# Windowed attention with group norm: PSUM as one ring of four bank pairs, and fixed engine orders over three tiles

### What does this kernel compute?

```python
def _L0_conv_ref(x, Wq, Wkv, Wo, bo, pos_emb):
    x = jnp.roll(x, shift=(-4, -4), axis=(1, 2))
    x_inp = x.reshape(nw, L, c)                    # nw = 2304 windows, L = 64 tokens, c = 64
    q = x_inp @ Wq
    kv = x_inp @ Wkv
    k, v = jnp.split(kv, 2, axis=-1)
    q = q.reshape(nw, HEADS, L, DH) * SCALE        # 8 heads of 64
    k = k.reshape(nw, HEADS, L, DH)
    v = v.reshape(nw, HEADS, L, DH)
    sim = jnp.einsum('bhid,bhjd->bhij', q, k) + pos_emb
    attn = jax.nn.softmax(sim, axis=-1)
    out = jnp.einsum('bhij,bhjd->bhid', attn, v)
    out = out.reshape(nw, L, HEADS * DH)
    out = out @ Wo + bo
    ...
    return jnp.roll(out, shift=(4, 4), axis=(1, 2))

x = x + _L0_conv_ref(_gn(x), Wq, Wkv, Wo, bo, pos_emb)   # _gn: group norm, 32 groups
```

### Which lines change?

The eight banks become one ring of four pairs, and the scores (`s`) and transposes (`t`) take their pairs in it, in the order in which TensorE fills them. A pair is given back bank by bank: every reader counts each bank, and the transposes count each half as filled. The weighting of a tile stands three tiles behind the scores in TensorE's order, where it stood two behind. Each engine has a written-out order over the three tiles of a step; the last part of k goes to ScalarE, the normalisation of x stands first in DVE's step where it stood in its second tile, and the maxima and sums of neighbouring tiles alternate.

```diff
@@ -49,50 +49,53 @@
 SET_TOK = TILES * L
 SIDE = WIN * SET_TOK
 STEP_X = 2 * SIDE
-PAIRS = 2
+PAIRS = 4
 V_PIECES = WIN * SLICES
 V_FLYING = 4
 CORNERS = ((0, 0), (1, 1), (0, 1), (1, 0))
 
...
 def ring_uses(steps):
 
-    uses = [(kind, 0, n) for kind, n in PROJECTIONS]
-    for turn in range(TILES * steps + TILES):
-        parts = parts_ahead(turn, steps)
-        uses += parts[0:1]
-        if 0 <= turn - BEHIND < TILES * steps:
-            uses.append(("o", turn - BEHIND))
-        uses += parts[1:2]
-        if output_step(turn, steps) is not None:
-            uses.append(("out", output_step(turn, steps)))
-        uses += parts[2:]
-    return {use: number for number, use in enumerate(uses)}
+    uses = [(kind, 0, n) for kind, n in AHEAD]
+
+    def parts(step, first, last):
+        if step + 1 < steps:
+            uses.extend((kind, step + 1, n) for kind, n in AHEAD[first:last])
+
+    def tile(kind, slot):
+        if 0 <= slot < TILES * steps:
+            uses.append((kind, slot))
+
+    for step in range(steps + 1):
+        slot = TILES * step
+        parts(step, 0, 1)
+        tile("s", slot)
+        parts(step, 1, 2)
+        tile("o", slot - 3)
+        parts(step, 2, 3)
+        tile("t", slot - 2)
+
+        parts(step, 3, 4)
+        tile("s", slot + 1)
+        parts(step, 4, 5)
+        tile("o", slot - 2)
+        parts(step, 5, 6)
+        tile("t", slot - 1)
+        parts(step, 6, 8)
+
+        tile("s", slot + 2)
+        tile("o", slot - 1)
+        parts(step, 8, 11)
+        tile("t", slot)
+        if step >= 1:
+            uses.append(("out", step - 1))
+    fills = itertools.accumulate(2 if use[0] == "t" else 1 for use in uses)
+    return {use: number for number, use in enumerate(uses)}, dict(zip(uses, fills))
...
         def free_of(use):
             return ring_free[use_of[use] % PAIRS]
 
-        def wait_filled(eng, use):
-
-            wait(eng, ring_filled, use_of[use] + 1)
+        def wait_filled(eng, use, but=0):
+
+            wait(eng, ring_filled, fills_of[use] - but)
 
         def wait_banks(eng, use):
 
-            wait(eng, free_of(use), use_of[use] // PAIRS)
-
-        def wait_read(eng, use):
-
-            wait(eng, free_of(use), use_of[use] // PAIRS + 1)
+            wait(eng, free_of(use), 2 * (use_of[use] // PAIRS))
+
+        def wait_read(eng, use, banks=2):
+
+            wait(eng, free_of(use), 2 * (use_of[use] // PAIRS) + banks)
 
         def wait_turned(eng, steps):
...
-            for turn in turns:
-                half_sums(turn - 1, 1)
-                probabilities(turn - 1, 0)
-                probabilities(turn - 1, 1)
-                below_max(turn, 0)
-                below_max(turn, 1)
+            for step in range(STEPS + 1):
+                slot = TILES * step
+                half_sums(slot - 1, 1)
+                below_max(slot, 0)
+                below_max(slot, 1)
+                probabilities(slot - 1, 0)
+                probabilities(slot - 1, 1)
+
+                half_sums(slot, 1)
+                below_max(slot + 1, 0)
+                below_max(slot + 1, 1)
+                probabilities(slot, 0)
+                probabilities(slot, 1)
+
+                half_sums(slot + 1, 1)
+                below_max(slot + 2, 0)
+                below_max(slot + 2, 1)
+                probabilities(slot + 1, 0)
...
-            def transposed(slot, half):
-                if not is_slot(slot):
-                    return
-                wait(act, pt_filled, of_pair(slot, half))
+            def read_pt(slot, half):
+
+                if not is_slot(slot):
+                    return
+                use = ("t", slot)
+                wait_filled(act, use, 1 - half)
                 if slot >= 1:
                     wait_filled(act, ("o", slot - 1))
-                nc.scalar.activation(pt_sb[:, half * HALF:(half + 1) * HALF, :], pt_ps[half][:, :, :],
-                                     ACT.Copy).then_inc(pt_made, 1)
+                nc.scalar.activation(pt_sb[:, half * HALF:(half + 1) * HALF, :],
+                                     banks_of(use)[half][:, :].rearrange("p (h i) -> p h i", h=HALF),
+                                     ACT.Copy).then_inc(free_of(use), 1)
...
-            for turn in turns:
-                exps(turn - 1, 0)
-                transposed(turn - BEHIND, 0)
-                exps(turn - 1, 1)
-                transposed(turn - BEHIND, 1)
-                read_part(part_ahead(turn, 0))
-                read_o(turn - BEHIND)
-                for which in range(1, 5):
-                    read_part(part_ahead(turn, which))
+                    nc.scalar.activation(o_sb[:, step % 2, :, w, tile].rearrange("p s h t -> p h s t"),
+                                         banks_of(use)[w][:, :].rearrange("p (h s t) -> p h s t", h=HEADS, s=SLICES),
+                                         ACT.Copy).then_inc(free_of(use), 1)
+
+            for step in range(STEPS + 1):
+                slot = TILES * step
+                exps(slot - 1, 0)
+                read_pt(slot - 3, 0)
+                read_pt(slot - 3, 1)
+                read_v(part_ahead(step, 0))
+                exps(slot - 1, 1)
+                read_v(part_ahead(step, 1))
+                read_o(slot - 3)
+                read_q(part_ahead(step, 2))
+
+                read_pt(slot - 2, 0)
+                read_pt(slot - 2, 1)
+                exps(slot, 0)
+                exps(slot, 1)
+                read_v(part_ahead(step, 4))
+                read_o(slot - 2)
+                read_q(part_ahead(step, 5))
+
+                read_pt(slot - 1, 0)
+                read_pt(slot - 1, 1)
+                exps(slot + 1, 0)
+                read_o(slot - 1)
+                exps(slot + 1, 1)
+                read_q(part_ahead(step, 8))
+                read_q(part_ahead(step, 9))
...
             def normalise_x(step):
+                if step >= STEPS:
+                    return
                 wait(dve, xin_loaded[step % XBUF], 32 * (step // XBUF + 1))
                 if step >= 2:
-                    wait_filled(dve, (PROJECTIONS[-1][0], step - 2, PROJECTIONS[-1][1]))
+                    wait_filled(dve, ("k", step - 2, LAST_PART["k"]))
...
-            for turn in turns:
-                step, tile = divmod(turn, TILES)
-                sums(turn - 1, 0)
-                sums(turn - 1, 1)
-                inverses(turn - 1)
-                read_part(part_ahead(turn, 0))
-                add_positions(turn, 0)
-                add_positions(turn, 1)
-                read_part(part_ahead(turn, 1))
-                maxima(turn, 0)
-                maxima(turn, 1)
-                finish(output_step(turn, STEPS))
-                if tile == 1 and step + 2 < STEPS:
-                    normalise_x(step + 2)
-                for which in range(2, 5):
-                    read_part(part_ahead(turn, which))
+                        in1=res[:, step % RESBUF, st], op0=ALU.add, op1=ALU.add).then_inc(free_of(use), 1)
+
+            for step in range(STEPS + 1):
+                slot = TILES * step
+                normalise_x(step + 2)
+                add_positions(slot, 0)
+                add_positions(slot, 1)
+                maxima(slot, 0)
+                sums(slot - 1, 0)
+                maxima(slot, 1)
+                sums(slot - 1, 1)
+                inverses(slot - 1)
+
+                read_k(part_ahead(step, 3))
+                add_positions(slot + 1, 0)
+                add_positions(slot + 1, 1)
+                sums(slot, 0)
+                maxima(slot + 1, 0)
+                maxima(slot + 1, 1)
+                sums(slot, 1)
+                inverses(slot)
+                read_k(part_ahead(step, 6))
+
+                read_k(part_ahead(step, 7))
+                add_positions(slot + 2, 0)
+                add_positions(slot + 2, 1)
+                sums(slot + 1, 0)
+                maxima(slot + 2, 0)
+                maxima(slot + 2, 1)
+                sums(slot + 1, 1)
+                inverses(slot + 1)
+                finish(step - 1)
...
             def scores(slot):
                 if not is_slot(slot):
                     return
                 step, tile = divmod(slot, TILES)
+                use = ("s", slot)
                 if tile == 0:
-                    wait_read(pe, ("q", step, LAST_PART["q"]))
-                    wait_read(pe, ("k", step, LAST_PART["k"]))
-                wait(pe, s_added, of_pair(slot - 1, 1))
+                    wait_read(pe, ("q", step, 3))
+                    wait_read(pe, ("k", step, 2))
+                    wait_read(pe, ("k", step, 3))
+                wait_banks(pe, use)
                 for h in range(HEADS):
                     for w, st in CORNERS:
                         r = slice(w * DH, (w + 1) * DH)
-                        last = mm(s_ps[w][st * L:(st + 1) * L, h, :], q_sb[r, step % 2, st, tile, h, :],
```

(169 more changed lines are left out.)

21 lines of the change are left out of this document (10 added, 11 removed).

### Where does the old version spend its time?

One profiled execution on the slowest core, in us unless ns is written; L12 is line 12 of the kernel. 1 busy time (PEld: TensorE's weight loads), 2 busy tenths in 40 slices (PEclk: granted clock), 3 DMA queues, 4 the chain that ended last, 5 costly groups with the idle time before them and its releaser, 6 DMA issues.

```text
span 651.1 us, 33172 instructions; the slowest of 8 cores (644.8 to 651.1 us)
## 1 busy us (share of the span) xinstructions
PE 540.0 (83%) x14696; PEld 402.8 (62%) x14696; DVE 419.8 (64%) x812; ACT 391.8 (60%) x773; POOL 353.7 (54%) x366
## 2 busy tenths in 40 slices
PE   0038789999989999899989999988899689998875
PEld 0014566766766676576676677676576566775764
DVE  3754776766876676576676677677476465775650
ACT  0025487676667667567657767657467376666542
POOL 0000666656755756656665666666466456655761
PEclk9999999999999999999999999999899899999986
DMA  8962565655555556565563556555546455563530
GB/s 231 320 206 50 94 113 100 113 113 116 78 110 123 83 105 96 94 119 110 85 126 91 88 116 113 117 79 106 115 60 98 95 83 112 84 91 95 72 55 14
DMA packets 45903, 69.51 MB, mean 107 GB/s; under 512 B 6208, under 2 KB 43072, under 8 KB 45760
## 3 DMA queue, kind: packets, MB, share of 16 engines
q1 hardware_dynamic: 44064, 66.08, 54.0%
q10 hardware_dynamic: 1696, 1.31, 0.8%
HBM read 24.90 MB, written 4.72 MB: 45 GB/s over the span
## 4 chain that ended last, share of the span: by engine, by line
issue 49%; POOL 38%; DMA 5%; PE 4%; ACT 1%; DVE 1%; POOLq 1%; SPq 0%; ACTq 0%; DVEq 0%
POOL e_in L329 18%; POOL probs L347 12%; POOL e_half L339 8%; DMA k_sb<-x_ch 5%; PE ring L588 1%; ACT v_tok L394 1%; DVE stats L460 1%; PE ring L675 1%; PE ring L573 1%; PE ring L599 1%; POOLq L207 0%; SPq L285 0%; PE pt_ps L640 0%; PE ring L658 0%; ACT e_sb L412 0%
## 5 line engine op out<-in xcount | busy, mean ns | idle before, releaser
L329 POOL TENSOR_TENSOR e_in<-s_pos,row_max 128x512 f32<-128x512 f32 x144 | 154.2, 1092 | 105.4 <-DVE row_max L515 105.3
L599 PE MATMUL ring<-xn,w_qkv 64*64 64x192 f32 x3072 | 167.2, 333 | 21.9 <-ACT o_sb L432 10.2
L347 POOL TENSOR_TENSOR probs<-e_sb,row_inv 128x512 f32<-128x512 f32 x144 | 147.2, 1044 | 59.1 <-DVE row_inv L532 59.1
L599 PEld LDWEIGHTS ring<-xn,w_qkv 64*64 64x64 f32 x3072 | 102.2, 133 | 88.0 <-ACT o_sb L432 38.5
L496 DVE COPY k_sb<-ring 128x384 f32<-128x384 f32 x192 | 97.4, 548 | 87.8 <-PE ring L599 87.7
L412 ACT ACTIVATE e_sb<-e_in 128x512 f32<-128x512 f32 x144 | 90.7, 631 | 86.2 <-POOL e_in L329 86.1
L339 POOL TENSOR_TENSOR e_half<-e_sb 128x256 f32<-128x256 f32 x72 | 52.5, 730 | 119.0 <-ACT e_sb L412 119.0
L432 ACT ACTIVATE o_sb<-ring 128x512 f32<-128x512 f32 x144 | 78.2, 595 | 61.0 <-PE ring L658 60.3
L385 ACT ACTIVATE q_sb<-ring 128x384 f32<-128x384 f32 x192 | 84.0, 495 | 30.7 <-PE ring L599 30.3
L658 PE MATMUL ring<-pt_sb,v_sb 64*64 64x64 f32 x4608 | 88.2, 221 | 14.1 <-issue 10.1
L420 ACT ACTIVATE pt_sb<-pt_ps 128x512 f32<-128x512 f32 x144 | 85.2, 592 | 15.4 <-PE pt_ps L640 15.2
(11 more groups left out here) (32 smaller groups left out, 230.5 us busy)
## 6 DMA issues: line engine op xcount, KB each, us to landing
v_sb<-v_tok SPq DMA_DIRECT2D x384, 96.0 KB
k_sb<-x_ch SPq DMA_DIRECT2D x18, 512.0 KB, 9.0
x_in<-x_steps SPq DMA_DIRECT2D x48, 192.0 KB, 5.3
res<-x_out SPq DMA_DIRECT2D x24, 192.0 KB, 5.0
out<-y_sb SPq DMA_DIRECT2D x24, 192.0 KB, 4.1
w_qkv<-wkv ACTq DMA_DIRECT2D x2, 256.0 KB, 10.5
w_qkv<-wq ACTq DMA_DIRECT2D x2, 128.0 KB, 8.9
pos_raw<-pos ACTq DMA_DIRECT2D x2, 128.0 KB, 7.5
```

The costliest lines, as they stand in the source:

```text
L329: pool.tensor_tensor(e_in[:, w], s_pos[:, w], row_max[:, w, :, None].broadcast_to([P, HEADS, L]), ALU.subtract).then_inc(sub_made, 1)
L347: pool.tensor_tensor(probs[:, par, :, w, :], e_sb[:, par, w], row_inv[:, par, w, :, None].broadcast_to([P, HEADS, L]), ALU.mult).then_inc( ...
L599: last = mm(banks_of(use)[st][w * DH:(w + 1) * DH, i * SET_TOK:(i + 1) * SET_TOK], w_qkv[r, col:col + DH], xn[r, step % 2, w * SET_TOK:(w ...
```

### How fast was the old version?

| | before |
|---|---|
| median of 3 runs | 659.38 us (650.41 to 666.0) |
| profiled execution | 652.86 us |
| its span, slowest core | 651.1 us (cores 644.8 to 651.1) |
| granted clock of the cores | 0.979 to 0.987 |
| PE busy | 540.0 us (83%) |
| PE weight loads busy | 402.8 us (62%) |
| DVE busy | 419.8 us (64%) |
| ACT busy | 391.8 us (60%) |
| POOL busy | 353.7 us (54%) |

### What was predicted before the run?

TensorE was taken to bound the steady part, busy 22.53 of 24 us. A 28.3 us loop against 24.2 adds 82 us in 20 steps, others give back 5: 659 + 82 - 5 = 736 us, range 698 to 768.

### Faster or slower?

Slower: a run takes 17.8% more time than it did.

| | before | changed |
|---|---|---|
| median, slowest core | 662.69 us (4 runs) | 772.42 us (4 runs, 769.9 to 788.49) |
| profiled execution | 652.86 us | 769.9 us |
| its span | 651.1 us | 768.1 us |
| granted clock of the cores | 0.979 to 0.987 | 0.889 to 0.904 |

The changed kernel takes 1.178 times as long (95% interval 1.158 to 1.198).

The account below looks back on a forecast made before the run.

Parts of the forecast that it names:

- a loop longer than the 24.2 us step: From weighting to weighting through SyncE, DVE and TensorE: 28.3 us, 4.1 us more a step in 20 steps, 82 us.
- 12 us of slack: Before the change, x landed near 368.4 and its normalisation came near 381, so 12 us to spare.
- the length of the loop: Eight DMAs 9.4, landing 5.1, normalisation 1.03, position sums 1.22, TensorE 11.2, handovers 0.4: 28.3 us.
- The first term: TensorE from the transposes to the weighting two tiles on: seven groups of about 1.1 and four of 0.88, 11.2 us.
- the falling clock: A clock that falls in TensorE's wait, named with landing times as making the range; given no size of its own.
- The second term: The x load's landing after the turning DMAs: 5.1 us in the sum, 3.4 to 7.1 for the range.
- The eight DMAs: DMAs on SyncE's queue that turn v after a step's last weighting: 9.4 us of the sum.
- the case without the loop: The load lands before DVE asks and the four pairs remove most gaps: 633 us; faster by over 2% had 0.10.
- TensorE's visible gaps: Gaps in TensorE's step, at most about 1.5 us; the case of 633 us removes 1.1 us in 24 steps.
- The busy time of 22.5 in 24 us: TensorE in the steady part, taken as the bound: busy 22.53 of 24 us at a granted clock of 1.00.

### Why the prediction had the loop right and its length too short

**What was right.** The forecast was slower, with 736 us as the likeliest and 698 to 768 as the range; the kernel took 772.4, so the range missed by 4 us. It named the cause beforehand: the second half of an x load stands in SyncE's queue behind eight of the DMAs that turn v, these wait for the weighting of a step's last tile, and the change moves that weighting later and the normalisation of x to the head of DVE's in-order step, so that weighting, DMAs, load, normalisation, position sums and TensorE's next weighting close into a loop longer than the 24.2 us step. This is the main cause of the measured outcome: in the changed kernel DVE waited 180 us for x in 21 steps and the period was 30.2 us; with the normalisation alone moved back to the second tile the wait was 7.4 us, the period 22.1 us and the time 649.6 us beside 663.3 before. With the load alone issued ahead of the turning DMAs it was 648.2 us.

**That both moves are needed** is shown. The prediction had 12 us of slack, a weighting some 4 us later and a normalisation some 16 us earlier. The late weighting without the early normalisation is the 649.6 us kernel, with next to no wait. The kernel before with only the normalisation moved to the head waited 3.3 us a step for x and took 667.9 beside 663.3 us. Both together waited over 8 us a step.

**The step that failed: the length of the loop, in two terms of its sum.** The prediction gave the loop 28.3 us, and it measured 30.2. The first term is TensorE's. It was priced with 11.2 us from rows at full clock, which with the two DVE instructions and the handovers made 13.9 us from the normalisation to the next turning DMAs. Measured are 15.1 us on average over 17 rounds. Each time round TensorE idles some 6 us, and in 17 of 18 rounds it then runs at a granted clock of 0.50 (1.2 GHz) for some microseconds: transposes 1.94 us and not 1.09, a part of k 1.56 and not 0.88, scores 1.93 and not 1.11. The prediction gave the falling clock to the upper end of its range and put no term in the sum. On one chip, products on a quarter of the array in that wait brought the stretch from 15.1 to 13.5 us, the period from 30.2 to 28.6 and the time from 784.4 to 757.1 us, with the DMAs and the landing unchanged.

The second term is the landing of x, priced with 5.1 us and measured with 5.9. The 5.1 us were the median of 21 x loads in the kernel before, first and second halves together. The loads that the loop waits for are those issued right behind eight turning DMAs, and on core 0 these already landed 5.6 us after their issue there (average of 20, 4.2 to 6.7), the others 4.5 us (average of 19). The eight DMAs took 9.1 us and not 9.4. Together the loop is 1.9 us longer a round, 38 us over 20 steps, and 736 + 38 = 774. That the kernel with the products came to 28.6 us, near the predicted 28.3, is in part chance: its landing was 6.1 us, and the other two terms were each 0.3 us under the sum's.

The Trainium skill's page TensorE: Matmul & The Clock Gate, section "HAM oscillation — how this bites in real kernels", tells of a loop whose wait for a DMA makes every round start at half rate. The trace agrees in 17 of 18 rounds, with 0.50 granted at or just behind the transposes, as after the 6.14 us wait; with the products in the wait the clock stayed at 1.00 in 11 of 19.

**The alternative that was undervalued.** For the case without the loop the prediction counted only TensorE's visible gaps, 1.1 us a step, and came to 633 us. Where the clock stayed up the kernel with the normalisation moved back ran at 22.1 us a step, 2.1 us less than before, and its cores took 575 to 600 us. The busy time of 22.5 in 24 us was that of one window, where seven windows average 22.2, and it overstated TensorE's work: a group of 64 products shows 1.11 us, but its end is modelled, and the next can start 0.93 us after its start (351.77 and 352.70 in the kernel before). The same 14,696 products show 540.0 us busy in the kernel before and 515.8 us on core 0 of that kernel, 1.0 us a step less, at mean clocks of 0.984 and 0.991. The 1.1 us read from the gaps were half of what was gained. On the slowest core most of this gain is not seen, as the other die ran at a clock of 0.86 to 0.89 there.

**What stays open.** Which of the shared ring, the three-tile distance and the written-out orders brings those 2.1 us was not tried, nor why that denser kernel is granted less clock on one die. How much of the 1.0 us of busy time is the modelled ends and how much the clock is not separated either.

### What carries over to other kernels?

When an order of work changes, list what waits on its events in queues that the change leaves alone. Here a load of x stood behind DMAs that waited for one matmul group; that group went later and the load's user went earlier, by some 4 and 16 us against a slack of 12. Ask where each user of a prefetch stands in its in-order engine, and put loads that depend on nothing ahead of transfers that wait. If a loop idles TensorE for several microseconds in each round, price the work after the wait from rows at the lower clock: transposes at 1.94 us here, not 1.09. And price a landing from the loads that stand where yours will stand: 5.6 us behind the turning DMAs, not the 5.1 of both kinds together.

### What did the hardware show?

Filling a wait does not always lift the slowest core. With six products on the whole array the median was 770.0 us, with one die at 0.85 to 0.89 in five of six runs; on another chip five on a quarter of it gave 757.1, beside 784.4 without. The number of products and the chip differ too, so that the share of the array makes the difference is not shown.

The kernel with the normalisation moved back, which has next to no wait for x, kept TensorE busy in 23.06 of 24 us on the die whose clock stayed up (four windows, 22.04 to 23.87). In all six runs the other die was granted 0.86 to 0.89, and in the profiled one it took 8% more time (640.0 against 590.9 us, medians of the dies). Its mean is not one level: on core 5 TensorE is busy for all of 200 to 240 us at a granted clock of 0.81, and for all of 260 to 270 us at 0.98. A gain seen in one die's rows need not reach the metric.

DVE's normalisation of the same 128x768 values took 0.68 us where GpSimd stood idle, 1.03 us in the kernel before and 1.42 us in the kernel with it moved back, both beside GpSimd's elementwise work. In that last kernel one normalisation ran from 304.93 to 306.35, and GpSimd's two subtractions and the two products behind them overlap all of it:

```profile
303.88 2.04 POOL L324 TENSOR_TENSOR e_in<-s_pos,row_max 128x512 f32<-128x512 f32 x2 [1.31 <-DVE row_max L566]
...
305.89 2.36 POOL L343 TENSOR_TENSOR probs<-e_sb,row_inv 128x512 f32<-128x512 f32 x2
```

The Trainium skill's page SBUF — State Buffer, section "SBUF: two separate sides", states that a DVE instruction in a two-port mode and GpSimd take a shared pair of ports in turn, each for its whole instruction. The trace agrees in kind: the longer times occur beside GpSimd's work alone. In the rows above the subtractions end at 305.92 and the normalisation 0.43 us later, and GpSimd's two products take 2.36 us, where such a pair takes 2.04 or 2.05 us in the rows around them that have no normalisation beside them.
